# One level of Strassen's method in the first layer of an FFN, on pairs of token blocks

### What is the reference?

```
def ffn(xn):                                 # xn: 2048 x 512
    sel = top_k((xn @ gate_w.T).sum(0), 2)   # two experts, the same for all tokens
    rw = softmax(logits[:, sel])
    h = gelu(einsum('nd,kdf->knf', xn, w1[sel]) + b1[sel])    # 512 -> 2048: the first layer
    y = einsum('knf,kfd->knd', h, w2[sel]) + b2[sel]          # 2048 -> 512: the second layer
    return einsum('nk,knd->nd', rw, y)
xn = layernorm(x)
s = attention(xn)        # rmsnorm, gate and W_out (2048 -> 512) at its end
out = x + s * silu(ffn(xn))
```

### What was edited?

The FFN now takes pairs of token blocks (1024 tokens), and it runs all 16 weight parts for the first pair and then all 16 for the second, 32 blocks in all. In 26 of them the first layer's product of a 2 x 2 arrangement (two halves of the hidden columns and two halves of the 512 inputs, times the two input halves and the two token blocks) is made from 7 products of half the depth in place of 8. This needs four sums and differences of weight quarters for each block (`w1_forms`, GpSimd), four of input quarters for each pair (`turn_sums`, `turn_differences`), and seven sums of results for each block (`combine`, VectorE), which read one product from its bank and the other operand from `parts`. The other six blocks (0, 1, 16, 17, 30, 31) multiply as before. The down matmuls of the block before are placed between the products. Every part's weights are loaded and split twice, `gate_acc` holds one pair, and the first pair's gates are written to DRAM in the middle of the FFN and read again in the last stage. The waits and counts follow.

```diff
-BLOCKS = [(n, sb) for n in range(len(FPARTS)) for sb in range(NSB)]
-NBLK = len(BLOCKS)
+NPART = len(FPARTS)
+PAIRS = NSB // 2
+PT_ = NT // PAIRS
+NBLK = PAIRS * NPART
+PLAIN = (0, 1, NPART, NPART + 1, NBLK - 2, NBLK - 1)
+FORMS = 7
+A11, S2, S3, A12, A22, S1, S4, A21 = range(FORMS + 1)
+T1, T2, T3, T4 = range(4)
+QT = 2 * P
 WO = 4
...
-            def up_part(i, k):
...
+            def plain_part(j, q, k):
+                ft, col = tile_of(j, q)
+                sb = 2 * (j // NPART) + col
...
+                elif k == 0:
+                    pe.wait_ge(S_["gelu"], 4 * (j - 1) + 2 if q == 0 else 4 * j)
...
+            def product(j, form, ps, hi, lo):
+                for k in range(2):
+                    cols = slice(k * P, (k + 1) * P)
+                    r = split3(pe, ps[:, :], form_cols("hi", form)[:, cols], form_cols("lo", form)[:, cols], hi[:, k, :], lo[:, k, :],
+                               k == 0, k == 1)
+                r.then_inc(S_["up"], 1)
...
-            def down(j):
...
+            def down(j, first, n):
...
                     if c == 0:
-                        pe.wait_ge(S_["ffn_lo"], n_ffn(n, 2))
-                        pe.wait_ge(S_["h_lo"], (j + 1) * NF)
+                        pe.wait_ge(S_["w2_lo"], j + 1)
+                        pe.wait_ge(S_["h_lo"], 4 * j + 2)
+                    elif c == CPS:
+                        pe.wait_ge(S_["h_lo"], 4 * j + 4)
                     if i >= 4:
                         pe.wait_ge(S_["acc"], i - 3)
...
+            def strassen_block(j):
+                h, begun = j // NPART, combs(j)
+                built = not strassen(j - 1)
+                pe.wait_ge(S_["w1_lo"], 2 * j + 1)
+                pe.wait_ge(S_["gelu"], 4 * (j - 1) + 2)
+                x_product(j, A11, bank[0], 0, 0)
+                down(j - 1, 0, 2)
+                pe.wait_ge(S_["gelu"], 4 * j)
+                if built:
+                    pe.wait_ge(S_["t_lo"], 4 * h + 2)
+                xt_product(j, S2, bank[1], T2)
+                down(j - 1, 2, 2)
+                if built:
+                    pe.wait_ge(S_["t_lo"], 4 * h + 3)
+                xt_product(j, S3, bank[2], T3)
+                pe.wait_ge(S_["w1_lo"], 2 * j + 2)
+                x_product(j, A12, bank[3], 1, 0)
+                down(j - 1, 4, 1)
+                pe.wait_ge(S_["part"], begun // 7 + 1)
+                if built:
+                    pe.wait_ge(S_["t_lo"], 4 * h + 4)
+                xt_product(j, A22, bank[0], T4)
+                down(j - 1, 5, 1)
+                pe.wait_ge(S_["combined"], begun + 1)
+                xt_product(j, S1, bank[1], T1)
+                down(j - 1, 6, 2)
+                pe.wait_ge(S_["combined"], begun + 2)
+                x_product(j, S4, bank[2], 1, 1)
...
+            plain(0, first=3)
+            down(0, 0, 2 * CPS)
+            plain(1)
+            for j in range(2, NBLK):
+                if strassen(j):
+                    strassen_block(j)
+                else:
+                    plain(j)
+                    down(j - 1, 0, 2 * CPS)
+            down(NBLK - 1, 0, 2 * CPS)
...
+            def w1_high(j, group):
+                if j == 0:
+                    act.wait_ge(S_["ffn_raw0"], 16)
+                    act.copy(fw_first[:, 0, :], raw_first[:, :]).then_inc(S_["w1_hi"], 2)
+                elif not strassen(j):
+                    act.wait_ge(S_["ffn_raw0"], 16 + 64 * j)
+                    if j > 1:
+                        act.wait_ge(S_["up"], ups(j - 1) + 6 if strassen(j - 1) else ups(j))
+                    act.copy(form_cols("hi", A11), raw_forms(A11))
+                    act.copy(form_cols("hi", A12, 2), raw_forms(A12, 2)).then_inc(S_["w1_hi"], 1)
+                    act.copy(form_cols("hi", S1), raw_forms(A21)).then_inc(S_["w1_hi"], 1)
+                elif group == 0:
+                    act.wait_ge(S_["w1_sums"], w1_sums(j + 1))
+                    act.wait_ge(S_["up"], ups(j - 1) + (3 if strassen(j - 1) else 2))
+                    act.copy(form_cols("hi", A11, 3), raw_forms(A11, 3)).then_inc(S_["w1_hi"], 1)
+                else:
+                    act.wait_ge(S_["up"], ups(j))
+                    act.copy(form_cols("hi", A12, 4), raw_forms(A12, 4)).then_inc(S_["w1_hi"], 1)
...
+            def w2_high(j):
+                act.wait_ge(S_["ffn_raw1"], 16 * (j + 1))
+                if j == 1:
+                    act.wait_ge(S_["up"], ups(1))
+                elif j:
+                    act.wait_ge(S_["down"], 2 * CPS * (j - 1))
+                act.copy(w2_all(j, "hi"), raw_down[:, :]).then_inc(S_["w2_hi"], 1)
...
+            def part(j):
+                act.wait_ge(S_["up"], ups(j) + 1)
+                if not strassen(j - 1):
+                    act.wait_ge(S_["t_lo"], 4 * (j // NPART) + 4)
+                act.copy(parts[:, 0, :], bank[0][:, :]).then_inc(S_["part"], 1)
+
+            def turn_high(h, form):
+                act.wait_ge(S_["t_dif"], 4 * h + xt_step(form))
+                act.copy(xt_rows("hi", form), xt_raw(form)).then_inc(S_["t_hi"], 1)
...
+            def strassen_block(j):
+                w1_high(j, 1)
+                held(j - 1)
+                part(j)
+                w2_high(j)
+                if j == NPART + 5:
+                    split_out(0)
+                if j == NPART + 9:
+                    split_out(1)
+                gelu(j, 0)
+                high(j, 0)
+                gelu(j, 1)
+                high(j, 1)
+                w1_high(j + 1, 0)
+                gelu(j, 2)
+                high(j, 2)
+
+            def plain_block(j):
+                if j > 1:
+                    held(j - 1)
+                if j == NPART + 1:
+                    for t in range(CPS, PT_):
+                        gate_tanh(t)
+                if j % NPART == 1:
+                    for form in (T1, T2, T3):
+                        turn_high(j // NPART, form)
+                gelu(j, 0)
+                gelu(j, 1)
+                w2_high(j)
+                if j % NPART == 1:
+                    turn_high(j // NPART, T4)
+                if j == NBLK - 2:
+                    split_out(2)
+                if j == NBLK - 1:
+                    split_out(3)
+                if j + 1 < NBLK:
+                    w1_high(j + 1, 0)
+                high(j, 0)
+                gelu(j, 2)
+                high(j, 2)
+                if j == NPART:
+                    for t in range(CPS):
+                        gate_tanh(t)
+                if j == NBLK - 1:
+                    held(j)
+                    turned_og(0)
...
+            def combine(j, dst, product, ps, part, done):
+                dve.wait_ge(S_["up"], ups(j) + product)
+                if part == 0:
+                    dve.wait_ge(S_["part"], combs(j) // 7 + 1)
+                if combs(j) + done:
+                    dve.wait_ge(S_["combined"], combs(j) + done)
+                dve.tensor_tensor(dst, bank[ps][:, :], parts[:, part, :], ADD).then_inc(S_["combined"], 1)
...
+                    if part == 0:
+                        if h and c == 0:
+                            dve.wait_ge(S_["g_out"], 16 * PT_)
+                        dve.tensor_scalar(gate_acc[:, c, :], bank[4 + c % CPS][:, :], rw[:, k, rows:rows + 1], None, MUL).then_inc(S_["acc"], 1)
                         continue
...
+            def turn_differences(h):
+                turn_difference(h, T1, T3, T1, 2)
+                turn_difference(h, T3, T2, T3, 3)
+                turn_difference(h, T2, T2, T1, 3)
+
+            def turn_low(h, form):
+                dve.wait_ge(S_["t_hi"], 4 * h + form + 1)
+                dve.tensor_tensor(xt_rows("lo", form), xt_raw(form), xt_rows("hi", form).bitcast(f32), SUB).then_inc(S_["t_lo"], 1)
+
+            def turn_lows(h):
+                for form in (T1, T2, T3):
+                    turn_low(h, form)
+                turn_difference(h, T4, T4, T2, 4)
...
+            def strassen_block(j):
+                held(j - 1)
+                down(j - 1, 0, 2)
+                combine(j, parts[:, 1, :], 2, 1, 0, 0)
+                down(j - 1, 2, 2)
+                swap_turn(j, 0)
+                if j == NPART + 5:
+                    scale_out(0)
+                if j == NPART + 9:
+                    scale_out(1)
+                combine(j, parts[:, 2, :], 3, 2, 1, 1)
+                dve.wait_ge(S_["h_lo"], 4 * j)
+                combine(j, hid[:, 0, :], 4, 3, 0, 0)
+                down(j - 1, 4, 1)
+                combine(j, hid[:, 1, :], 5, 0, 2, 2)
+                low(j, 0)
+                down(j - 1, 5, 1)
+                dve.wait_ge(S_["h_lo"], 4 * j + 1)
+                combine(j, hid[:, 0, :], 6, 1, 2, 2)
+                low(j, 1)
+                combine(j, parts[:, 1, :], 6, 1, 1, 2)
+                down(j - 1, 6, 2)
+                low(j, 2)
+                swap_turn(j, 1)
+                dve.wait_ge(S_["h_lo"], 4 * j + 2)
```

(133 more changed lines are left out.)

562 lines of the change are left out of this document (280 added, 282 removed).

### What does the profiler show before the change?

One profiled execution on the slowest core, in us unless ns is written; L12 is line 12 of the kernel. 1 busy time (PEld: TensorE's weight loads), 2 busy tenths in 40 slices (PEclk: granted clock), 3 DMA queues, 4 the chain that ended last, 5 costly groups with the idle time before them and its releaser, 6 DMA issues.

```text
span 2028.2 us, 39342 instructions
## 1 busy us (share of the span) xinstructions
PE 1959.4 (97%) x13642; PEld 1665.1 (82%) x13642; DVE 1317.7 (65%) x2953; ACT 911.1 (45%) x2571; POOL 848.0 (42%) x2221
## 2 busy tenths in 40 slices
PE   5799999999999999999999899999999999999999
PEld 3578888888888888888888788888888888887887
DVE  6777878787778787878876455555555444447442
ACT  4465556565656555555655522222323232324211
POOL 1466667676766666766766310001112011111111
PEclk8899999999999999999999999999999999999999
DMA  4133543544354434454434224333433533303441
GB/s 129 47 83 87 101 94 87 95 84 95 81 102 93 97 82 95 86 101 95 93 81 87 78 60 94 83 83 73 96 90 72 117 82 95 94 3 129 149 156 62
DMA packets 386869, 183.19 MB, mean 90 GB/s; under 512 B 249328, under 2 KB 367984, under 8 KB 384624
## 3 DMA queue, kind: packets, MB, share of 16 engines
q1 hardware_dynamic: 353488, 176.68, 37.3%
q10 hardware_dynamic: 33184, 4.01, 1.3%
HBM read 134.21 MB, written 46.40 MB: 89 GB/s over the span
## 4 chain that ended last, share of the span: by engine, by line
PE 60%; issue 12%; POOL 11%; DVE 8%; DMA 5%; ACT 2%; SPq 2%; ACTq 0%; POOLq 0%; DVEq 0%
PE bank L352 16%; PE bank L354 16%; PE bank L353 16%; POOL V L1808 4%; POOL prod L1806 4%; DMA VT<-v_dram 3%; PE bank L588 2%; PE bank L599 2%; PE bank L615 1%; PE bank L567 1%; DVE cvx_v L1384 1%; POOL y_out L1862 1%; PE bank L486 1%; PE bank L577 1%; DMA A_in<-a_dram 1%
## 5 line engine op out<-in xcount | busy, mean ns | idle before, releaser
L1806 POOL TENSOR_TENSOR prod<-A_in,V 128x60 f32<-128x60 f32 (+24 forms) x992 | 300.6, 303 | 245.7 <-DMA A_in<-a_dram 175.3
L1808 POOL TENSOR_TENSOR V<-V,prod 128x60 f32<-128x60 f32 (+24 forms) x992 | 310.8, 313 | 77.7
L1138 ACT ACTIVATE hid<-bank,bias 128x512 f32<-128x512 f32 x128 | 88.3, 690 | 455.3 <-PE bank L354 453.5
L1852 POOL TENSOR_TENSOR ffn_w_lo<-ffn_raw,ffn_w_hi 128x1024 fp32r<-128x1024 f32 x32 | 77.9, 2436 | 468.4 <-ACT ffn_w_hi L1128 464.4
L1592 DVE TENSOR_TENSOR h_lo<-hid,h_hi 128x512 fp32r<-128x512 f32 x128 | 91.2, 713 | 265.6 <-ACT h_hi L1145 265.6
L1606 DVE SCALAR_TENSOR_TENSOR gate_acc<-bank,rw,gate_acc 128x512 f32<-128x512 f32 x240 | 177.6, 748 | 58.8 <-PE bank L354 58.8
L352 PE MATMUL bank<-ffn_w_hi,h_hi 128*128 128x512 f32 x512 | 199.3, 389 | 1.2 <-DVE h_lo L1592 1.0
L352 PE MATMUL bank<-xn_hi,ffn_w_hi 128*128 128x512 f32 x512 | 200.3, 391 | 0.0
L354 PE MATMUL bank<-xn_hi,ffn_w_lo 128*128 128x512 f32 x512 | 199.2, 389 | 0.0
L353 PE MATMUL bank<-xn_lo,ffn_w_hi 128*128 128x512 f32 x512 | 199.2, 389 | 0.0
L353 PE MATMUL bank<-ffn_w_lo,h_hi 128*128 128x512 f32 x512 | 199.2, 389 | 0.0
(11 more groups left out here) (226 smaller groups left out, 5064.9 us busy)
## 6 DMA issues: line engine op xcount, KB each, us to landing
E<-eg_dram SPq DMA_DIRECT2D x64, 256.0 KB, 7.4
A_in<-a_dram SPq DMA_DIRECT2D x32, 512.0 KB, 4.0
og_dram<-og SPq DMA_DIRECT2D x64, 256.0 KB, 2.2
ffn_raw<-w SPq DMA_DIRECT2D x32, 512.0 KB, 3.9
og_x<-og_dram SPq DMA_DIRECT2D x256, 64.0 KB, 2.5
ogT_dram<-og_y SPq DMA_DIRECT2D x64, 256.0 KB, 2.4
og_in<-ogT_dram SPq DMA_DIRECT2D x16, 1024.0 KB, 5.2
decb<-dec_dram SPq DMA_DIRECT2D x120, 128.0 KB, 4.0
```

Source lines behind the costliest of these rows:

```text
L1138: act.activation(hid[:, i % 2, :], bank[i % 4][:, :], ACT.Gelu_apprx_tanh, bias=bias1[:, k, f * NF + ft:f * NF + ft + 1]).then_inc(S_["gel ...
L1806: pool.tensor_tensor(prod[:, 0:m, 0:n], column, V[:, vb, 0:m, j:j + 1].to_broadcast([P, m, n]), MUL).then_inc(S_["product"], 1)
L1808: pool.tensor_tensor(V[:, vb, 0:m, j + 1:B32], V[:, vb, 0:m, j + 1:B32], prod[:, 0:m, 0:n], ADD).then_inc(S_["solve_step"], 1)
L1852: pool.tensor_tensor(fw[m, "lo", n % 2][:, :], raw[:, i % 2, :], fw[m, "hi", n % 2][:, :].bitcast(f32), SUB).then_inc(S_["ffn_lo"], 1)
```

### How long did it take before?

| | |
|---|---|
| time, median of 3 runs | 2030.8 us (2030.16 to 2031.95) |
| the profiled execution | 2030.24 us, its span 2028.2 us |
| TensorE matmul busy | 1959.4 us, 97% of the span, 13642 matmuls |
| VectorE, ScalarE, GpSimd busy | 65%, 45%, 42% |
| mean granted TensorE clock | 0.989 |

### Did it help?

Run time went up by 0.62%.

| | before | after |
|---|---|---|
| median | 2031.4 us (6 runs) | 2044.1 us (2042.1 to 2050.4, 6 runs) |
| ratio after/before | | 1.0062, 95% interval 1.0051 to 1.0073 |
| profiled execution, its span | 2030.24, 2028.2 us | 2042.87, 2041.1 us |
| matmuls | 13642 | 13486 |
| first to last down matmul that reads `h_hi` | 1162.2 to 1847.8: 685.6 us | 1168.4 to 1861.8: 693.4 us |

The kernel became 0.62% slower; 2007 us had been forecast. Down matmuls are those of the second layer, up matmuls those of the first. Of the 12.9 us between the spans, 7.8 lie between the first and the last down matmul, and the last stage takes 1.1 less. Another 6.2 lie ahead of the first one, 2.1 of them a longer wait just before it; the other 4.1 are in the attention stage, which the change leaves alone but for a few semaphores.

The account below looks back on a forecast made before the run. TensorE was taken to set the FFN's pace, Strassen blocks included. From 2030.8 us, minus 35.4 for saved matmuls, plus 4.5 and 8 at two seams, came 2008 us; 2007 us was predicted, range 1995 to 2027.

Parts of the forecast that it names:

- the seven products save 35.4 us: Strassen blocks of the FFN: 6 of 96 matmuls fewer in each of 26 block pairs, 156 x 226.7 ns = 35.4 us saved.
- VectorE's seven sums fit beside TensorE: Strassen blocks: VectorE, with seven added sums of about 0.73 us, has 16.1 us of work against TensorE's 20.4 us.
- only two seams lose, 12.5 us in all: FFN seams: time is lost only at block 2, about 4.5 us, and at blocks 16 and 17, about 8 us.
- The switch from plain to Strassen blocks at block 2: Block 2: its weight sums stand on GpSimd behind the second GELU, w2's split and late loads; about 4.5 us idle TensorE.
- The middle, blocks 16 and 17: Blocks 16 and 17: gates, their stores and input differences precede the first accumulation; fifth down product waits about 8 us.
- each instruction keeps the duration of its row: FFN: VectorE and GpSimd work summed from profiled durations, low parts 717 ns, GpSimd's 2816 columns about 7 us.
- The rival: Strassen blocks: VectorE needs 22 us instead of 20.4, 26 blocks give back 41 us, about 2050 us; chance of slower 0.06.

### Why the prediction missed: the gain was real, the seams were mis-sized

**Main cause of the outcome.** Between the first and the last matmul of the second FFN layer, TensorE loses 43.9 us to waits and to half clock behind them, against 0.8 us before. That is more than the 35.4 us that its 156 fewer matmuls save; with 2.1 us more of waiting just ahead of this stretch and the attention stage's scatter the kernel went from 2031.4 to 2044.1 us. The long waits stand at the start, where plain blocks meet Strassen blocks, where the first half's gates are made, and at three Strassen blocks near which W_out is split. In 13 undisturbed Strassen blocks in a row there are none.

**That the seven products save 35.4 us: right.** In 265 us of Strassen blocks TensorE was busy for 264.7, so each of the 156 matmuls saved is worth its 226.6 ns. With Strassen's method taken out and the token halves kept, the stretch from the first to the last matmul of the second layer took 730.1 us, with it 693.4. That these 36.7 us come so near to 35.4 is in part luck, as the waits of the two kernels lie at different places and happen to add up to nearly the same (45.3 and 43.9 us).

**That VectorE's seven sums fit beside TensorE: right for the blocks.** In the same 265 us VectorE was busy for 211.5, 80% (79% was forecast). The sums took 0.68 us each (0.73). That the share was hit is partly luck: the four low parts took 3.5 us a block in place of 2.9 and the bias additions, 1.4 us a block, weren't in the sum, while the seven sums took 4.7 in place of 5.1 and neighbours overlap a little in the profile. The order has little room: in three of the traces with small edits one or two waits of 2.2 to 2.9 us appear in these blocks too, in one of them behind a held VectorE instruction.

**That only two seams lose, 12.5 us in all: wrong, and this is the step that failed.** Four terms:

- The switch from plain to Strassen blocks at block 2 was put at 4.5 us and cost 9.3. The wait was 5.7 us; 0.8 us more came at the next product, and the half clock cost the rest. In the 4.4 us behind the wait the granted clock was 0.50, the lower of the two levels (1.2 of 2.4 GHz), and matmuls started 427 ns apart in place of 227. The forecast had no term for the clock at all. Over the FFN some 12 us of the 43.9 are such slow starts. With block 2's weight sums made early it cost 6.6.
- The middle, blocks 16 and 17, where the second token half begins, was put at 8 us, from a wait of the fifth down product for a bank; it cost 14.3, and the longest wait was another: TensorE stood 6.0 us before the second product of block 17, which asks for the fourth GELU of block 16, and that came behind four tanh and gate pairs that run in turn on two engines. The fifth down product then waited only 2.0 us. With the first half's gates left out the middle cost 4.4 us and the kernel went to 1.0015 of the one before, in place of 1.0062, so the gates are worth 9.9 us there and some 9.5 of the whole time.
- The splits of W_out near blocks 22 and 26 weren't in the sum; the waits there and one near block 27 cost 18 us. GpSimd waited 6.8 us for W_out's high part and then took 4.6 us for its low part, both ahead of the next block's weight sums. Before the change the same 4.6 us instruction ran in the FFN too and TensorE lost nothing; that a part's weights then lasted for 43 us and not 20 is the likely reason, which no run isolates.
- The start, with the wait before the first down matmul, cost 5.0 us against 1.3. The first down product now needs the third tile of the first layer, not the second.

**That each instruction keeps the duration of its row: wrong for one kind.** GpSimd was summed as 7 us of 20 and put down as harmless. It was busy for 9.7 us of each Strassen block (126.4 us in 13): the 2816 columns of the forecast leave out the 1024 of the second layer's low part. And a VectorE instruction with two operands in SBUF waited for GpSimd's to end: low parts took 0.69 us alone and 1.41 us beside GpSimd, at most 3.88, while the sums with one operand in PSUM took 0.68 either way. With GpSimd's instructions in pieces of 256 columns the low parts beside it took 0.89 us, at most 1.87. The Trainium skill, page "SBUF — State Buffer", section "SBUF: two separate sides", calls the port pair of these two engines "an exclusive lock, not a bandwidth split", for VectorE instructions with two SBUF inputs against a GpSimd one that reads SBUF. This trace agrees: a low part that began 1.3 us into a GpSimd instruction of 4.62 us took 3.88.

**Why one remedy alone gave nothing.** As ratios to the kernel before, putting the weights ahead of W_out's split on GpSimd gave 1.0068, block 2's weight sums early 1.0059, GpSimd's work in pieces of 256 columns 1.0061 (the change as made: 1.0062). All three together gave 1.0009, 2032.6 us. The two causes meet where W_out is split: from 400 us after the start of the second layer on, the lost time was 18.0 us as made, 18.3 with the order alone, 19.5 with the pieces alone and 11.5 with all three. With the order alone TensorE waited behind a held VectorE instruction in place of the weights; with the pieces alone the weights came later still. At block 2 the early weight sums alone gave all that was gained there (9.3 to 6.6). Both orders without the pieces weren't run. Together the three edits take 8.8 us of the 43.9; the gates account for 9.9, and the two weren't run together. Some 25 us weren't taken apart by a run of their own: block 2's remaining 6.6, the start, the middle's remaining 4.4, and the waits that moved a block on. Why each stands is not shown.

**The rival.** The forecast's strongest way to the other side was slower Strassen blocks, at 22 us in place of 20.4, for 2050 us. The time, 2044.1, came near it, but not by this way: 13 of them in a row kept their pace.

### What carries over to other kernels?

An algorithm that saves TensorE work pays only if the neighbours of its steady state are planned too: write down for each seam which queue entry must be done by when, and what stands ahead of it in that queue, before the steady state is tuned. A matmul saved is worth 0.227 us here, and one wait of 6.0 us with the slow clock behind it 8.0.

Halving the reach of a loaded weight (43 us to 20) can turn a rare long instruction of a helper engine into a wait. Give such work short pieces and a place behind what the next block needs, and try both at once: here either alone measured as nothing.

### What did the runs show of the hardware that wasn't expected?

- VectorE with two operands in SBUF beside GpSimd: 0.69 us became up to 3.88 us (4.99 with the split of W_out late), and not so with one operand in PSUM (0.68 us in both cases) or with one operand only (transposes, 0.70 us in both). It holds the other way as well: a GpSimd sum of 256 columns took 0.74 us alone and 1.71 beside VectorE's input differences.
- The clock: in the FFN the granted clock fell to 0.50, 1.2 of 2.4 GHz, at the six waits of 2.2 to 6.0 us (3.3, 5.7, 6.0, 5.5, 3.5 and 2.2), and at none of the shorter ones; together this cost some 12 us. The length of the wait alone doesn't decide it: with the first half's gates left out, waits of 3.3, 3.5 and 2.2 us at the same places passed with the clock at 1.00. The Trainium skill, page "TensorE: Matmul & The Clock Gate", section "What's actually happening", says that the throttled state is the default and activity releases it. The trace agrees in that each of these falls came with a wait and ended with matmuls running.
- A stage that a change leaves alone still moved by up to 8 us in its end from trace to trace, as much as most of these edits are worth or more. So the stretch between two marks inside the FFN was compared beside the whole time.
